# Attention in two phases: all maxima first, then the steps in pairs

## The diff under test

The maxima of all groups come first, in 32 units of 1024 keys: two matmuls into two PSUM banks and one reduction over both, with three such slots. The last group's keys and the queries of groups 2 and 3 are computed beside units 2 to 13. Each group has its own place for the turned maxima, all laid by SyncE. Then come the 32 steps in pairs: two rounds of scores, two exps, and the two rounds with the values of the pair before. The probabilities of a group are added by GpSimd (three tiles; two in the last group) and VectorE (five; four in the last), VectorE joins both sums, and TensorE sums the rows of the joined one only (in the last group also those of tiles 6 and 7 directly). There are six places for probabilities where there were four, and two banks take turns for a group's output. The second copy of the laid query rows is made by GpSimd for groups 0 and 1.

```diff
-NS = GH * QT * HALF
-NPT = 4
-LAG = 2
+N_UNIT = GH * QT
+N_UNITS = G * N_UNIT
...
+SLOTS = 3
+KEY_UNITS = range(2, 2 + ET * HALF)
+QUERY_UNITS = {10: (2, 0), 11: (2, 2), 12: (3, 0), 13: (3, 2)}
+TURN_UNITS = {g: (g + 1) * N_UNIT + 6 for g in range(G - 1)}
+SIDE_LAG = 1
+POOL_TILES = [(0, 1, 2)] * (G - 1) + [(0, 1)]
+DVE_TILES = [(3, 4, 5, 6, 7)] * (G - 1) + [(2, 3, 4, 5)]
+PE_TILES = [()] * (G - 1) + [(6, 7)]
+POOL_BEFORE = [sum(len(t) - 1 for t in POOL_TILES[:g]) for g in range(G + 1)]
+DVE_BEFORE = [sum(len(t) for t in DVE_TILES[:g]) for g in range(G + 1)]
+NPT = 6
+PAIRED = 2
...
+    def n_placed(g):
+        return 16 * (3 * GH + 1 + (g == G - 1))
...
         def place_keys(g):
-            sp.wait_ge(rows_set, g + 1)
+            sp.wait_ge(rows_set, min(g + 1, G - 1))
             sp.wait_ge(key_low, (g + 1) * HALF)
+            if g == G - 1:
+                sp.dma_start(k_rows[g][MAX_ROW:NR].bitcast(F32), k_rows[0][MAX_ROW:NR].bitcast(F32)).then_inc(key_placed[g], 16)
...
+        def place_max(g):
+            sp.wait_ge(max_taken, g + 1)
+            sp.dma_start(q_rows[MAX_ROW:MAX_ROW + 1, g, :, :].bitcast(F32).rearrange("o j (q l) -> o (j q) l", l=P),
+                         mt[:, g, :].bitcast(F32)).then_inc(max_placed[g], 16)
         for g in range(G - 1):
             place_keys(g)
+        place_keys(G - 1)
         place_queries(N_LAID, G)
-        place_keys(G - 1)
+        for g in range(G):
+            place_max(g)
...
+        for g in range(N_LAID):
+            pool.wait_ge(query_high, g + 1)
+            for j in range(GH):
+                pool.tensor_copy(q_rows[QUAD:2 * QUAD, g, j, :],
+                                 q_part[QUAD * j:QUAD * (j + 1), 0, g, :].bitcast(F32)).then_inc(query_again, 1)
         for g in range(G):
-            for kt in range(1, N_ACC[g]):
+            for i, kt in enumerate(POOL_TILES[g]):
                 step = g * KT + kt
-                if kt == 1 and g >= 2:
-                    pool.wait_ge(summed, g - 1)
-                if kt >= 2:
-                    pool.wait_ge(added, ACC_BEFORE[g] + kt - 1)
                 pool.wait_ge(exp_done, step + 1)
-                before = pt[(step - 1) % NPT] if kt == 1 else acc[g % 2]
-                pool.tensor_tensor(acc[g % 2][:], before[:], pt[step % NPT][:], ALU.add).then_inc(added, 1)
+                if i == 0:
+                    continue
+                if i == 1 and g >= 2:
+                    pool.wait_ge(dve_added, DVE_BEFORE[g - 1])
+                if i >= 2:
+                    pool.wait_ge(pool_added, POOL_BEFORE[g] + i - 1)
+                before = pt[(step - 1) % NPT] if i == 1 else pool_acc[g % 2]
+                pool.tensor_tensor(pool_acc[g % 2][:], before[:], pt[step % NPT][:], ALU.add).then_inc(pool_added, 1)
...
+        def query_high_part(g):
             act.wait_ge(query_filled, g + 1)
...
+        def maximum(n):
+            dve.wait_ge(unit_filled, n + 1)
+            dve.reduce_max(mx[:, n // N_UNIT, n % N_UNIT:n % N_UNIT + 1], unit_bank(n), AX.X).then_inc(unit_read, 1)
         def take_maxima(g):
             dve.wait_ge(max_turned, g + 1)
+            dve.tensor_copy(mt[:, g, :], bank[0:N_UNIT, TURN, g * P:(g + 1) * P]).then_inc(max_taken, 1)
         def invert_sum(g):
+            dve.wait_ge(summed, g + 1)
             if g >= 2:
                 dve.wait_ge(o_normed, g - 1)
+            dve.reciprocal(rsum[:, g % 2, :], bank[:, ATT + g % 2, Q:2 * Q]).then_inc(sum_inverted, 1)
         def normalise(g):
             dve.wait_ge(sum_inverted, g + 1)
+            dve.tensor_tensor(o[:, g, :], bank[:, ATT + g % 2, 0:Q], rsum[:, g % 2, :], ALU.mult).then_inc(o_normed, 1)
         query_low_part(0)
+        for n in range(N_UNITS):
+            maximum(n)
+            made = n - SIDE_LAG
+            if n == 0:
                 query_low_part(1)
+            if made in KEY_UNITS and (made - KEY_UNITS[0]) % ET == ET - 1:
+                key_parts(G - 1, (made - KEY_UNITS[0]) // ET)
+            if made in QUERY_UNITS and QUERY_UNITS[made][1] + 2 == ET:
+                query_low_part(QUERY_UNITS[made][0])
+            for g in range(G - 1):
+                if made == TURN_UNITS[g]:
+                    take_maxima(g)
+        for g in range(G - 1):
+            if TURN_UNITS[g] >= N_UNITS - SIDE_LAG:
+                take_maxima(g)
+        take_maxima(G - 1)
+        for g in range(G):
+            for i, kt in enumerate(DVE_TILES[g]):
+                step = g * KT + kt
+                dve.wait_ge(exp_done, step + 1)
+                if i == 0:
+                    continue
+                if i == 1 and g >= 2:
+                    dve.wait_ge(summed, g - 1)
+                if i >= 2:
+                    dve.wait_ge(dve_added, DVE_BEFORE[g] + i - 1)
+                before = pt[(step - 1) % NPT] if i == 1 else acc[g % 2]
+                dve.tensor_tensor(acc[g % 2][:], before[:], pt[step % NPT][:], ALU.add).then_inc(dve_added, 1)
+            dve.wait_ge(pool_added, POOL_BEFORE[g + 1])
+            dve.wait_ge(dve_added, DVE_BEFORE[g + 1] - 1)
+            dve.tensor_tensor(acc[g % 2][:], acc[g % 2][:], pool_acc[g % 2][:], ALU.add).then_inc(dve_added, 1)
+            invert_sum(g)
+            normalise(g)
...
+        def unit(n):
+            g, j, qt = n // N_UNIT, n % N_UNIT // QT, n % QT
+            if n % N_UNIT == 0:
+                pe.wait_ge(key_placed[g], n_placed(g))
                 if g == 0:
                     pe.wait_ge(q_ones_set, 1)
                 elif g >= N_LAID:
                     pe.wait_ge(query_placed, 16 * 3 * GH)
+            if g < N_LAID and qt == 0:
+                pe.wait_ge(query_copied, g * GH + j + 1)
+                pe.wait_ge(query_again, g * GH + j + 1)
                 pe.wait_ge(query_low, g * GH + j + 1)
+            unit_free(n - SLOTS)
+            for h in range(HALF):
+                ins = pe.matmul(bank[:, 2 * (n % SLOTS) + h, :], q_rows[0:MASK_ROW + 1, g, j, qt * P:(qt + 1) * P],
+                                k_rows[g][0:MASK_ROW + 1, j, h * L:(h + 1) * L], start=True, stop=True)
+            ins.then_inc(unit_filled, 1)
+        def unit_free(n):
+            if n >= 0:
+                pe.wait_ge(unit_read, n + 1)
         def turn_maxima(g):
             if g == 0:
                 pe.wait_ge(query_low, lows(G))
             else:
                 pe.wait_ge(max_taken, g)
+            pe.wait_ge(unit_read, (g + 1) * N_UNIT)
+            pe.transpose(bank[0:N_UNIT, TURN, g * P:(g + 1) * P], mx[:, g, :], ident[:]).then_inc(max_turned, 1)
         def scores_again(step):
             g, kt = step // KT, step % KT
+            if kt == 0:
+                pe.wait_ge(max_placed[g], 16)
             if step >= 2:
                 pe.wait_ge(exp_done, step - 1)
+            else:
+                unit_free(N_UNITS - 2 + step)
             for j in range(GH):
                 ins = pe.matmul(bank[:, EXP + 2 * (step % 2) + j // 2, j % 2 * Q:(j % 2 + 1) * Q],
                                 k_rows[g][:, j, kt * P:(kt + 1) * P], q_rows[:, g, j, :], start=True, stop=True)
             ins.then_inc(scored, 1)
+        def sum_rows(g, probs, stop):
             for j in range(GH):
+                ins = pe.matmul(bank[D1 * j:D1 * (j + 1), ATT + g % 2, Q:2 * Q], ones[:, 0:D1], probs[:, j, :], start=False, stop=stop,
                                 skip_group_check=True)
             return ins
         def attend(step):
             g, kt = step // KT, step % KT
             pe.wait_ge(exp_done, step + 1)
+            if kt == 0 and g == 0:
+                unit_free(N_UNITS - 3)
+            if kt == 0 and g >= 2:
+                pe.wait_ge(o_normed, g - 1)
             for j in range(GH):
+                ins = pe.matmul(bank[D1 * j:D1 * (j + 1), ATT + g % 2, 0:Q], vals[:, kt, g * P + D1 * j:g * P + D1 * (j + 1)],
                                 pt[step % NPT][:, j, :], start=(kt == 0), stop=(kt == KT - 1), skip_group_check=True)
+            if kt in PE_TILES[g]:
+                ins = sum_rows(g, pt[step % NPT], False)
             ins.then_inc(pv_done, 1)
+        def sum_group(g):
+            pe.wait_ge(dve_added, DVE_BEFORE[g + 1])
+            sum_rows(g, acc[g % 2], True).then_inc(summed, 1)
         def output_product(t):
             if t == 0:
                 pe.wait_ge(*weight_loaded("Wo2"))
+                pe.wait_ge(max_taken, G)
             pe.wait_ge(o_normed, t + 1)
             for m in range(ET):
+                ins = pe.matmul(out_bank(m), tile_of(W["Wo2"], t, m), o[:, t, :], start=(t == 0 and m % 2 == 0),
                                 stop=(t == ET - 1), skip_group_check=True)
                 if t == ET - 1:
                     ins.then_inc(out_filled, 1)
...
+        for n in range(N_UNITS):
+            unit(n)
+            if n in KEY_UNITS:
+                key_fill(ET * (N_KEYS - HALF) + n - KEY_UNITS[0] + 1)
+            if n in QUERY_UNITS:
+                g, t = QUERY_UNITS[n]
```

(176 more changed lines are left out.)

72 lines of the change are left out of this document (5 added, 67 removed).

## The program it belongs to

```python
a = _layer_norm(audio_kv, ln_gamma, ln_beta)
Q = (hidden_states @ Wq.T).reshape(B, Tt, HEADS, HEAD_DIM).transpose(0, 2, 1, 3)
K = (a @ Wk.T).reshape(B, Ta, HEADS, HEAD_DIM).transpose(0, 2, 1, 3)
V = (a @ Wv.T).reshape(B, Ta, HEADS, HEAD_DIM).transpose(0, 2, 1, 3)
scores = jnp.einsum('bhtd,bhsd->bhts', Q, K) * scale
scores = jnp.where(mask, scores, jnp.float32(-jnp.inf))
attn = jax.nn.softmax(scores, axis=-1)
out = jnp.einsum('bhts,bhsd->bhtd', attn, V)
out = out.transpose(0, 2, 1, 3).reshape(B, Tt, D) @ Wo.T
return hidden_states + jnp.tanh(gate) * out
```

## Where the time went without the edit

| what | value |
|---|---|
| median of 3 runs | 309.18 us |
| profiled execution, slowest core | span 304.0 us (cores 300.6 to 304.0) |
| busy over the span: PE, DVE, ACT, POOL | 271.0, 194.7, 96.6, 117.9 us |
| PE busy between 232 and 247 us | 14.27 of 15.00 us, granted clock 1.00 |
| PE busy between 247 and 262 us | 14.06 of 15.00 us, granted clock 1.00 |
| first scores; first step; scores of the last step end | 208.3; 229.9; 292.2 us |
| row sums of one step's probabilities on PE (L1463 x8) | 0.43 us in the chain |
| a step's round with the values (L1473 x8) behind row sums, 293.20 | 0.43 us in the chain |
| query transfers (L496), from issue to landing, median | 2.0 us |
| last exp ends; end | 293.3; 304.0 us |
| DVE 128x256 in which both inputs lie in SBUF (L1051), GpSimd busy | 1106 ns |
| DVE 128x256 with one input in PSUM (L1084), GpSimd idle | 423 ns |
| DVE reciprocal 128x256 | 1737 ns |
| DVE 128x256, one input in PSUM (L1020) | 418 ns |

### One profiled run, no edit

The page is one execution under the profiler, slowest core; times in us unless marked ns, Lnnn a source line. Parts: engine busy times, 40 slices in busy tenths (PEclk is TensorE's granted clock), DMA queues, the critical chain, the costliest instruction groups (busy, mean ns, idle before and its releaser), DMA issues.

```text
span 304.0 us, 3824 instructions; the slowest of 8 cores (300.6 to 304.0 us)
## 1 busy us (share of the span) xinstructions
PE 271.0 (89%) x1406; PEld 159.8 (53%) x1406; DVE 194.7 (64%) x358; ACT 96.6 (32%) x156; POOL 117.9 (39%) x77
## 2 busy tenths in 40 slices
PE   0468999968999999999999999997798999999883
PEld 0423646854454335543456757885545554557452
DVE  1484679499619999899143537237979868760413
ACT  2151023723332101111343152207304556464730
POOL 1002545005314568365294000040007968486740
PEclk9978899995999999999999999999999999999996
DMA  6999965619236539450400193780034600000001
GB/s 143 250 343 330 308 213 128 148 56 289 73 106 170 140 77 293 91 156 9 138 2 0 40 285 73 162 195 15 0 95 89 132 2 1 2 2 2 1 2 69
DMA packets 15747, 35.18 MB, mean 116 GB/s; under 512 B 2558, under 2 KB 4511, under 8 KB 15472
## 3 DMA queue, kind: packets, MB, share of 16 engines
q1 hardware_dynamic: 15664, 34.92, 41.9%
q10 hardware_dynamic: 64, 0.02, 0.0%
HBM read 26.72 MB, written 1.05 MB: 91 GB/s over the span
## 4 chain that ended last, share of the span: by engine, by line
PE 77%; DVE 12%; ACT 4%; DMA 3%; issue 2%; POOL 0%; SPq 0%; DVEq 0%
PE bank L1096 12%; PE bank L1296 10%; PE bank L1343 9%; PE bank L1456 5%; PE bank L1473 5%; PE bank L1107 5%; DVE mx L1027 4%; PE bank L1435 3%; PE bank L1217 3%; PE bank L1141 3%; PE bank L1489 3%; DMA xtok<-in_xtok 3%; PE bank L1277 2%; PE bank L1266 2%; PE bank L1258 2%; PE bank L1115 2%
## 5 line engine op out<-in xcount | busy, mean ns | idle before, releaser
L541 POOL TENSOR_TENSOR rs<-st,r_sb 128x514 f32<-128x514 f32 x32 | 37.9, 1186 | 54.3 <-DVE st L884 46.9
L1027 DVE TENSOR_REDUCE mx<-bank 128x1 f32<-128x512 f32 x64 | 41.6, 684 | 11.8 <-PE bank L1435 11.4
L769 ACT ACTIVATE pt<-bank 128x1024 f32<-128x1024 f32 x32 | 32.8, 1024 | 26.2 <-PE bank L1456 26.0
L884 DVE TENSOR_TENSOR_SCAN st<-bank,kv 128x256 f32<-128x256 f32 x64 | 40.3, 672 | 0.0
L574 POOL TENSOR_TENSOR acc<-acc,pt 128x1024 f32<-128x1024 f32 x15 | 35.9, 2392 | 2.6 <-ACT pt L769 1.7
L1435 PE MATMUL bank<-k_rows,q_rows 97*128 97x512 f32 x64 | 27.8, 477 | 5.1 <-ACT q_rows L749 2.5
L1296 PE MATMUL bank<-w_Wv,c 128*128 128x512 f32 x64 | 30.5, 607 | 0.4 <-ACT c L659 0.4
L1343 PE MATMUL bank<-c,w_Wk 128*128 128x512 f32 x64 | 30.1, 595 | 0.0
L1456 PE MATMUL bank<-q_rows,k_rows 98*128 98x256 f32 x128 | 23.7, 307 | 0.0
L1456 PEld LDWEIGHTS bank<-q_rows,k_rows 98*128 98x128 f32 x128 | 17.6, 189 | 11.0 <-issue 8.2
L874 DVE TENSOR_TENSOR kv<-vb,bank 128x512 f32<-128x512 f32 x32 | 21.7, 681 | 1.7
(11 more groups left out here) (181 smaller groups left out, 451.6 us busy)
## 6 DMA issues: line engine op xcount, KB each, us to landing
vb<-v_rows SPq DMA_DIRECT2D x16, 512.0 KB, 5.9
k_rows<-k_part SPq DMA_DIRECT2D x48, 128.0 KB
w_Wv<-in_Wv SPq DMA_DIRECT2D x2, 1024.0 KB, 16.9
w_Wk<-in_Wk SPq DMA_DIRECT2D x2, 1024.0 KB, 9.8
ctok<-in_ctok SPq DMA_DIRECT2D x2, 1024.0 KB, 16.7
w_Wo<-in_Wo SPq DMA_DIRECT2D x2, 1024.0 KB, 15.2
xtok<-in_xtok SPq DMA_DIRECT2D x2, 512.0 KB, 6.2
w_Wr<-in_Wr SPq DMA_DIRECT2D x1, 1024.0 KB, 16.8
```

What stands on the lines that cost most here:

```text
L541: pool.tensor_tensor(rs[:, u % NRS], st[:, u % 2], r_sb[:, u // NPAIR, :].unsqueeze(1).to_broadcast([P, PAIR, OWN]), ALU.mult).then_inc(rs ...
L769: act.activation(pt[step % NPT][:].rearrange("p (e j) q -> p e (j q)", e=2), bank[:, e:e + 2, :], ACT.Exp, scale=SCALE).then_inc(exp_done, 1)
L884: ins = dve.tensor_tensor_scan(st[:, u % 2, i, 1:OWN], bank[:, WPS + m // 2, m % 2 * KV:(m % 2 + 1) * KV], kv[:, u % 2, i, :], 0.0, ALU.mu ...
L1027: dve.reduce_max(mx[:, g % 2, i % HALF, n:n + 1], bank[:, tile % 2, :], AX.X).then_inc(scores_read, 1)
```

## A guess before measuring

VectorE paces the maxima, which end near 264 us after an 11 us stall; pairs (36 us) and outputs and sums (7) reach 308, the tail (10.5) a span of 318.5, 14.5 over before: 323 us, 314 to 330.

## On the chip

Change in run time: +4.0%.

The changed kernel takes 320.93 us (median of 4 runs, 320.69 to 322.14), beside 308.73 us for the kernel before (4 runs, 307.04 to 311.13): a ratio of 1.0401, 95% interval 1.0336 to 1.0467, so 4.0% slower.

What follows compares the result with a forecast made beforehand.

Steps and rivals of the forecast that it cites:

- a wait for transfers: Before unit 16: placed queries of groups 2 and 3 queue behind the last group's keys, landing at 244; engines stand 11 us.
- The rest of the two phases: Whole kernel: maxima no longer hide under the steps, against fewer row sums (3 us) and halved switches (about 5 us).
- The maxima at 1.21 us a unit: First phase, at VectorE's pace: a reduction over 1024 should take 1.22 us, since 256 to 512 elements adds 0.26 us.
- the forecast's terms: Second phase, from near 264: pairs 36 us in all, three output rounds and three sums 7; last exp ends near 308.
- The pairs: Second phase: two exps of 1.02 us, two score rounds, two value rounds and waits, 2.25 us a pair, 36 us in all.
- the gain of pairing: Steps on TensorE: halving the switches between score rounds and rounds with the values saves about 5 us.
- The tail: After the last exp: about 10.5 us as before (293.3 to 304.0), giving a span of 318.5.
- the 308 written for 307: End of the steps: the last exp ends near 308, after maxima ending near 264 and terms of 36 and 7 us.
- VectorE beside GpSimd: Adds in the steps: VectorE may lose time beside GpSimd; its adds, about 8.3 us a group of 10.8, leave room.
- The last step, from span to time: Whole kernel: span of 318.5 against 304.0, 14.5 us more, so 323.5 us.

## Looking back

### Why the prediction was right

The forecast was 323 us, within 314 to 330, slower; it is 320.93 us.

**The main cause: a wait for transfers, held.** The forecast said that unit 16, the first whose maxima need the queries of group 2, would wait 11 us for the queries of groups 2 and 3, since SyncE's queue issues the last group's keys first, fourteen transfers, and then twelve for the queries. VectorE waited 11.72 us, and the second half of the maxima ended at 264.7 us (forecast 264). With those queries laid by the engines instead of by transfers the kernel took 312.02 us, 1.3% over the kernel before (0.1 to 2.4) instead of 4.0%: by the ratios (1.0401 - 1.0128, of 308.7 us) that is 8.4 us. It is less than the wait, as six extra copies of 0.42 us take 2.5 us and 1.3 us are waited one unit earlier. With the queries only moved ahead of the keys VectorE waited 8.32 us and the kernel took 317.99 us. The time is in issuing: twelve issues took 7.59 us, with the DMA engines busy for 0.42 of the time, and the first score followed 1.5 us behind the last. The Trainium skill, page "DMA: Bandwidth & Descriptors", section "Issuing engines are not separate DMA queues", says that issuing from several engines saves only the sequencer's time, usually small beside the transfer. For one of these transfers that agrees (0.63 us to issue, 2.0 us to land); for twelve in a row the sequencer's time was the larger part, 7.6 of 9.1 us.

**The rest of the two phases nearly cancels, held.** Without the wait the sum of the forecast comes out 3.5 us above the kernel before (14.5 - 11); the measured spans leave 3.0 us (14.7 - 11.7). The maxima at 1.21 us a unit (forecast 1.22, from an addition over 256 elements and a reduction over 512, two different operations) no longer hide beside the steps; the steps shrank from 62.6 to 44.4 us. For the steps the forecast's terms add up to 43 us, from 264 to 307, though it wrote 308.

**The pairs, sized a little off.** The forecast put a pair at 2.25 us; it takes 2.18 in the mean (a group takes 11.17 us, less 1.99 for the output and 0.48 for the sums, for four pairs). It put the gain of pairing at 5 us; at full clock it is 0.92 us a group, 3.7 us. But with the steps unpaired the kernel took 332.4 us, 12 us more than paired, as TensorE stayed at half clock until 289 us on the slowest core.

**The clock was left out: a missed term.** The forecast has no term for TensorE's clock. It is at 0.50 of 2.4 GHz (1.2 GHz) from 236 to 271 us. With TensorE kept busy through the stall the kernel took 321.73 us, and the clock fell all the same in the maxima behind it, where VectorE sets the pace. Half clock does not slow the maxima, but costs 2.1 us where the steps begin: the first six pairs take 13.34 us from exp to exp, and 11.27 us on a core that kept its clock, in the kernel with the queries laid by the engines and TensorE kept busy through the first phase. The Trainium skill, page "TensorE: Matmul & The Clock Gate", Part 1, has half rate as the default, released by activity; the trace agrees in direction, with 0.50 in the stall and 1.00 from 272 us, 8 us into the steps.

**The tail, 1.2 us too long.** The forecast took over the tail of the kernel before, 10.5 us; it is 9.3 us. The last output product takes 1.99 us at a granted clock of 1.00, and took 3.01 us before, with the clock at 0.62 in that stretch, though TensorE had stood idle for 2.34 us ahead of it in both kernels.

**Luck in the sum.** The missed clock (2.1 us) was hidden by two terms that were too long, the tail (1.2 us) and the sixteen pairs at 0.07 us each (1.1 us), and the late start of the steps (265.0, forecast 264) by the 308 written for 307. So the span agrees within 0.2 us (318.7, forecast 318.5), closer than its terms do.

**VectorE beside GpSimd, held.** The forecast said that VectorE may lose time beside GpSimd, and that its adds leave room for it. In the second and third group the first add ran into one of GpSimd's: it took 2.71 us at 282.44, since GpSimd ran one from 281.72 to 284.08; alone it takes 1.23. VectorE's and GpSimd's timelines of the changed kernel:

```profile
282.44 2.71 DVE L1076 TENSOR_TENSOR acc<-pt,pt 128x1024 f32<-128x1024 f32 x1
285.26 3.88 DVE L1076 TENSOR_TENSOR acc<-acc,pt 128x1024 f32<-128x1024 f32 x3
```
```profile
281.72 2.36 POOL L579 TENSOR_TENSOR pool_acc<-pool_acc,pt 128x1024 f32<-128x1024 f32 x1
```

No row sum waited for it. The only wait of a row sum for VectorE is 0.3 us, in the last group, whose first add took 1.22 us. The Trainium skill, page "SBUF — State Buffer", section "Who interferes with whom", has a VectorE instruction with two SBUF inputs contend with a GpSimd one that reads SBUF. The trace agrees: the reciprocal, which reads PSUM, takes its 1.76 us beside GpSimd too.

**The last step, from span to time, was some 2.6 us off.** The forecast added the difference of the spans to the median of before, 309.18 us, and so 5 us to the span of 318.5; the 318.7 us belong to a run of 320.74 us, 2.0 above its span. The profiled execution of before, with a span of 304.0 us, was probably a quicker one than the median: another run of it with a longest span of 303.9 us took 305.7 us.

What stays open: why the clock comes back at such different times, from core to core and with the order of the steps. Of the remaining 1.3%, or 4 us, some 1.4 us are the half clock at the start of the steps, by the first six pairs on single cores (12.69 against 11.27 us). No run shows it in the time: the one that kept TensorE busy through the whole first phase (309.8 to 314.1 us) was too scattered, and on most cores its clock fell as the steps began.

### What to carry to other kernels

Before work is moved ahead into a phase of its own, list what its later units read and which queue brings it. Here 26 issues of 0.6 us on one queue began at 227 us and ended at 243.6, and VectorE stood idle from 234.7, waiting for the unit that needed the last of them; before the change TensorE had steps to work on meanwhile. Here it cost less to have engines do the small rearrangements than to issue a dozen transfers (2.5 us of copies on VectorE against an 11.7 us wait). The maxima, in which TensorE waits for VectorE, were not slowed by half clock, but the steps, which TensorE bounds, paid for it at their start. And where a kernel is timed by its slowest core, read the clock of all cores: one core's recovery, late or early, is not that of the others.

### What was not expected of the hardware

- TensorE fell to half clock without a long gap ahead of it, in a phase in which VectorE sets the pace: kept busy through the stall, it was at 1.00 until 249 us and at 0.50 from 250, with waits of 0.4 us between the units from 244 on, and one of 1.9 us ahead of them. A unit is 0.46 us of scores at full clock for 1.14 us of reduction; at half clock PE shows as busy for 20.73 of 22.00 us (with the queries laid by the engines).
- At half clock it did not recover at once, and not at one time: with unpaired steps PE is busy without a gap, yet at 0.50 until 289 us on one core and until 266 us on another of the same execution. With the paired order all eight cores were back at 1.00 between 267 and 272 us. What makes the difference stays open.
- Back to back, the reduction of 1.21 us runs every 1.14 us (eight in 9.12).
- Adds on VectorE and GpSimd can delay each other in turn. On one core of the kernel with laid queries and a busy TensorE, GpSimd's (from 266.04) took 3.21 instead of 2.36 us behind VectorE's that ran to 267.04, and VectorE's next took 3.19 instead of 1.23 behind GpSimd's.
